# Gated delta rule on one NeuronCore: blocks ordered by token tiles instead of by head parity, one matrix product fewer per half, and other scale factors

## What was changed

- A round now holds the 16 blocks of four token tiles and all four heads, instead of those of all tiles and the heads of one parity. `inner` issues its matmuls in an order in which neighbouring ones use other row and column halves of the array.
- The scan starts from beta over the squared key length instead of from the inverse key length, and the second spread (`dbbc`) with its VectorE product (`dts`) is gone. The values are multiplied by the key length (`irk`) instead of by beta, which scales the unknowns. `lT` no longer shares its buffer with that product.
- The two rounds use the PSUM halves the other way round, so the key-key products of a round can be written before its scan has ended. The first level of the inversion, and the mask of the loop's first level on GpSimd, are done round by round.
- ScalarE: function tables are named ahead by `preload_act_table_set` (silu at the start, then one table for ln and exp, silu again); the decay's exponential, the last gate tile and the inverse query lengths stand elsewhere in its order. TensorE: the last gate product and the value projections stand elsewhere.
- The last level and `xbd` take the second round first and wait for all of `x` and of `xt` at once.

```diff
         rss = sb("rss", [P, 2, NT, HG])
-        rq, rk, beta = rss[:, 0, :, :], rss[:, 1, :, :], rden[:, 1, :, :]
+        irk = sb("irk", [P, NT, HG])
+        rq, rk2, beta = rss[:, 0, :, :], rss[:, 1, :, :], rden[:, 1, :, :]
         ea = sb("ea", [P, HG])
...
         dt = c.dk[:, :, :].rearrange("p k (a s) -> p (k a) s", s=S)
-        dts = sb("dts", [P, NB, S])
+        lT, aT = sb("lT", [P, NB, S]), dt
         lc = sb("ldiag", [P, NB, 32])
...
         xT = sb("xinvT", [P, NB, 32])
-        lT, aT = dts, dt
         bv = qkv[:, 0:4, :].rearrange("p a (t h n) -> p (a t) h n", h=HG, n=VD)
...
         def blk(t, hh):
-            return (hh % 2) * 16 + t * 2 + hh // 2
+            return 16 * (t // 4) + 8 * (hh % 2) + 2 * (t % 4) + hh // 2
...
             pool.wait_ge(z["rss"], 1)
-            pool.tensor_tensor(bk[:, :, :], beta, rk, ALU.mult).then_inc(z["bk"], 1)
+            pool.tensor_tensor(bk[:, :, :], beta, rk2, ALU.mult).then_inc(z["bk"], 1)
+            pool.wait_ge(z["bk"], 1)
             for r in range(2):
-                pool.tensor_tensor(irep[:, 16 * r:16 * r + 16, :].rearrange("p (t c) n -> p t c n", c=2),
-                                   i2[:, :].unsqueeze(1).unsqueeze(1).to_broadcast([P, NT, 2, S]),
-                                   rk.rearrange("p t (c r) -> p r t c", r=2)[:, r, :, :].unsqueeze(3).to_broadcast([P, NT, 2, S]),
-                                   ALU.mult).then_inc(z["irep"], 1)
-            pool.wait_ge(z["lc"], 2)
-            pool.tensor_tensor(lm[:, :, :], lc[:, :, :], mt[:, 1:2, :].to_broadcast([P, NB, 32]), ALU.mult).then_inc(z["lm"], 1)
+                pool.tensor_tensor(irep[:, 16 * r:16 * r + 16, :].rearrange("p (e a) n -> p e a n", e=2),
+                                   i2[:, :].unsqueeze(1).unsqueeze(1).to_broadcast([P, 2, 8, S]),
+                                   bk[:, 4 * r:4 * r + 4, :].rearrange("p t h -> p (t h)").rearrange("p (a e) -> p e a", e=2)
+                                   .unsqueeze(3).to_broadcast([P, 2, 8, S]), ALU.mult).then_inc(z["irep"], 1)
+            for r in range(2):
+                pool.wait_ge(z["lc"], r + 1)
+                pool.tensor_tensor(lm[:, 16 * r:16 * r + 16, :], lc[:, 16 * r:16 * r + 16, :],
+                                   mt[:, 1:2, :].to_broadcast([P, 16, 32]), ALU.mult).then_inc(z["lm"], 1)
             pool.wait_ge(z["ssq"], 1)
...
             def inverse_lengths(g, src):
...
                 act.wait_ge(z["lss"], 2 - g)
-                act.activation(rss[:, g, :, :], lss[:, g, :, :], ACT.Exp, scale=-0.5).then_inc(z["rss"], 1)
+                act.activation(rss[:, g, :, :], lss[:, g, :, :], ACT.Exp, scale=-1.0 if g else -0.5).then_inc(z["rss"], 1)
+
             def diagonal(r):
...
-            def factors_out(lv):
-                for g in range(4):
-                    act.wait_ge(z["y"], 4 * (lv - 1) + g + 1)
+            def factors_out(lv, order=range(4)):
+                for n, g in enumerate(order):
+                    act.wait_ge(z["y"], 4 * (lv - 1) + n + 1)
                     act.activation(octet(y, g), Y[g], ACT.Copy).then_inc(z["yout"], 1)
+            act.preload_act_table_set("silu_and_others")
             tap(0)
-            act.wait_ge(z["g"], 1)
-            act.activation(dec[:, :, :], sp[:, :, :], ACT.Exp, scale=-1.0).then_inc(z["dec"], 1)
             tap(1)
-            act.wait_ge(z["gproj"], 1)
-            act.activation(c.gate[:, NT - 1, :], bank[7], ACT.Copy).then_inc(z["graw"], 1)
             silu(0)
             squares(0)
             tap(2)
             silu(1)
             squares(1)
             tap(3)
+            act.preload_act_table_set("natural_log_exp_and_others")
             act.wait_ge(z["eps"], 2)
...
             inverse_lengths(1, by_head(bank[3]))
+            act.wait_ge(z["g"], 1)
+            act.activation(dec[:, :, :], sp[:, :, :], ACT.Exp, scale=-1.0).then_inc(z["dec"], 1)
+            act.activation(irk[:, :, :], lss[:, 1, :, :], ACT.Exp, scale=0.5).then_inc(z["irk"], 1)
+            act.wait_ge(z["gproj"], 1)
+            act.activation(c.gate[:, NT - 1, :], bank[0], ACT.Copy).then_inc(z["graw"], 1)
+            act.preload_act_table_set("silu_and_others")
             silu(2)
+            silu(3)
+            diagonal(0)
             tap(4)
-            silu(3)
             squares(2)
             squares(3)
+            silu(4)
             tap(5)
-            silu(4)
-            diagonal(0)
+            diagonal(1)
+            act.wait_ge(z["ssq"], 1)
+            rows_out(bank[2])
+            silu(5)
             tap(6)
-            silu(5)
-            diagonal(1)
+            act.wait_ge(z["lrt"], 2)
+            act.activation(lsum[:, :, :].rearrange("p t (c n) -> p t c n", c=2), by_head(bank[3]), ACT.Copy).then_inc(z["lsum"], 1)
             tap(7)
-            act.wait_ge(z["ssq"], 1)
-            rows_out(bank[0])
-            act.wait_ge(z["lrt"], 2)
-            act.activation(lsum[:, :, :].rearrange("p t (c n) -> p t c n", c=2), by_head(bank[1]), ACT.Copy).then_inc(z["lsum"], 1)
             factors_out(1)
             silu(6)
             silu(7)
...
             gates_out(6, NT)
-            factors_out(5)
+            act.preload_act_table_set("natural_log_exp_and_others")
+            act.wait_ge(z["lsum"], 1)
+            inverse_lengths(0, lsum[:, :, :].rearrange("p t (c n) -> p t c n", c=2))
+            act.preload_act_table_set("sqrt_and_others")
+            factors_out(5, (2, 3, 0, 1))
             act.wait_ge(z["bdz"], 4)
             act.wait_ge(z["xt"], 4 * (LEVELS - 1))
-            for r in range(2):
+            for r in (1, 0):
                 for q in range(4):
...
                     act.activation(xbd[r][rows, :, rows], xT[rows, 16 * r:16 * r + 16, :], ACT.Copy).then_inc(z["xbd"], 1)
-            act.wait_ge(z["lsum"], 1)
-            inverse_lengths(0, lsum[:, :, :].rearrange("p t (c n) -> p t c n", c=2))
-            act.preload_act_table_set("sqrt_and_others")
             act.wait_ge(z["gw"], NT)
...
             def decays(r):
...
                 dve.wait_ge(z["irep"], r + 1)
-                dve.tensor_tensor_scan(half(dt, r), ps[:, 0:1024], half(irep, r), 0.0, ALU.mult, ALU.add).then_inc(z["scan"], 1)
+                at = 1024 * (1 - r)
+                dve.tensor_tensor_scan(half(dt, r), ps[:, at:at + 1024], half(irep, r), 0.0, ALU.mult, ALU.add).then_inc(z["scan"], 1)
+
+            def weighted(r):
+                at = 1024 * r
                 dve.wait_ge(z["scan"], r + 1)
-                dve.wait_ge(z["dbbc"], r + 1)
-                dve.tensor_tensor(half(dts, r), half(dt, r), ps[:, 1024:2048], ALU.mult).then_inc(z["dts"], 1)
-
-            def weighted(r):
-                dve.wait_ge(z["dts"], r + 1)
                 dve.wait_ge(z["kk"], r + 1)
-                dve.tensor_tensor(half(lT, r), half(dts, r), ps[:, 0:1024], ALU.mult).then_inc(z["lT"], 1)
+                dve.tensor_tensor(half(lT, r), half(dt, r), ps[:, at:at + 1024], ALU.mult).then_inc(z["lT"], 1)
+
+            def attended(r):
+                at = 1024 * (1 - r)
+                dve.wait_ge(z["lT"], r + 1)
                 dve.wait_ge(z["kq"], r + 1)
-                dve.tensor_tensor(half(aT, r), half(dt, r), ps[:, 1024:2048], ALU.mult).then_inc(z["aT"], 1)
+                dve.tensor_tensor(half(aT, r), half(dt, r), ps[:, at:at + 1024], ALU.mult).then_inc(z["aT"], 1)
+
+            def first_level(r):
+                octo = slice(16 * r, 16 * r + 16)
+                dve.wait_ge(z["lc"], r + 1)
+                dve.tensor_tensor(xT[:, octo, :], lc[:, octo, :], mt[:, 0:1, :].to_broadcast([P, 16, 32]), ALU.mult
+                                  ).then_inc(z["xt0"], 1)
+                dve.wait_ge(z["xt0"], r + 1)
+                for g in (2 * r, 2 * r + 1):
+                    octo = slice(8 * g, 8 * g + 8)
+                    dve.tensor_tensor(xT[:, octo, :], mt[:, 5:6, :].to_broadcast([P, 8, 32]), xT[:, octo, :], ALU.subtract
+                                      ).then_inc(z["xt"], 1)
+                for g in (2 * r, 2 * r + 1):
+                    dve.wait_ge(z["xt"], g + 1)
+                    dve.transpose(octet(x_, g), octet(xT, g)).then_inc(z["x"], 1)
             for i in range(4):
                 conv(i)
-            for r in range(2):
-                decays(r)
-                conv(4 + r)
-                weighted(r)
+            decays(0)
+            weighted(0)
+            first_level(0)
+            attended(0)
+            conv(4)
+            decays(1)
+            weighted(1)
+            conv(5)
+            attended(1)
+            first_level(1)
+
             def mask_level(lv):
...
-            dve.wait_ge(z["lc"], 2)
-            dve.tensor_tensor(xT[:, :, :], lc[:, :, :], mt[:, 0:1, :].to_broadcast([P, NB, 32]), ALU.mult).then_inc(z["xt0"], 1)
-            dve.wait_ge(z["xt0"], 1)
-            for g in range(4):
-                octo = slice(8 * g, 8 * g + 8)
```

(109 more changed lines are left out.)

## The program it belongs to

```python
q = _causal_conv_silu(h @ Wq, conv_q_w).reshape(b, t, H, Kd)
k = _causal_conv_silu(h @ Wk, conv_k_w).reshape(b, t, H, Kd)
v = _causal_conv_silu(h @ Wv, conv_v_w).reshape(b, t, H, Vd)
q = _l2norm(q) * Kd ** (-0.5)
k = _l2norm(k)
g = -jnp.exp(A_log) * jax.nn.softplus(h @ Wa + dt_bias)
beta = jax.nn.sigmoid(h @ Wb)

def step(S, inp):
    q_t, k_t, v_t, g_t, b_t = inp
    S = S * jnp.exp(g_t)[..., None, None]
    kv = jnp.einsum('bhk,bhkv->bhv', k_t, S)
    delta = (v_t - kv) * b_t[..., None]
    S = S + k_t[..., :, None] * delta[..., None, :]
    o = jnp.einsum('bhk,bhkv->bhv', q_t, S)
    return (S, o)
...
o = _rmsnorm(o, o_norm_w) * jax.nn.silu(gate)
x = x + o.reshape(b, t, VAL_DIM) @ Wo
```

## The kernel as it stood

| | before |
|---|---|
| time, median of 3 | 707.71 us (707.33 to 709.63) |
| profiled execution: its time / its span | 709.67 / 707.9 us |
| TensorE matmul / weight load busy | 611.5 / 456.4 us |
| VectorE / ScalarE / GpSimd busy | 384.8 / 336.7 / 128.8 us |
| mean granted TensorE clock, share of full | 0.937 |
| 436.8 to 489.0 us: PE, DVE, ACT, POOL busy; clock | 49.39, 35.02, 29.97, 12.73; 0.94 |
| 489.0 to 530.0 us: PE, DVE, ACT, POOL busy; clock | 31.51, 29.95, 19.33, 25.66; 0.87 |
| 530.0 to 560.0 us: PE, DVE, ACT, POOL busy; clock | 27.21, 19.17, 17.98, 1.53; 0.89 |

### Its profile

How to read it: one execution, slowest core, us unless ns; L and a number is a source line. 1 busy time by engine, 2 the same in 40 slices (tenths; PEclk the granted TensorE clock), 3 DMA queues, 4 the chain that set the end, 5 groups by cost and what they waited for, 6 DMA issues and landing times. The chain is left out here.

```text
span 707.9 us, 20741 instructions
## 1 busy us (share of the span) xinstructions
PE 611.5 (86%) x8548; PEld 456.4 (64%) x8548; DVE 384.8 (54%) x912; ACT 336.7 (48%) x928; POOL 128.8 (18%) x191
## 2 busy tenths in 40 slices
PE   4779989999899999999477988998699895499995
PEld 2447766665466666666356765465689785498995
DVE  6426788885534445442347884877755874011111
ACT  1325655553444544544146763763367245144351
POOL 2002211001100000000142443323640112112111
PEclk9869999999999999999768999999799997799998
DMA  5950000001600000000040000000000005996010
GB/s 159 317 177 2 3 2 2 2 17 56 134 1 1 2 1 2 1 2 1 8 154 2 3 3 1 1 2 2 4 3 1 1 1 222 326 378 234 26 30 21
DMA packets 32717, 40.80 MB, mean 58 GB/s; under 512 B 8030, under 2 KB 27999, under 8 KB 32384
## 3 DMA queue, kind: packets, MB, share of 16 engines
q1 hardware_dynamic: 28672, 32.24, 14.0%
q0 software_dynamic: 1520, 4.38, 1.8%
q10 hardware_dynamic: 2448, 3.09, 1.5%
HBM read 35.33 MB, written 4.90 MB: 57 GB/s over the span
## 5 line engine op out<-in xcount | busy, mean ns | idle before, releaser
L391 ACT ACTIVATE a_pr<-a_bank,a_nms 128x160 f32<-128x160 f32 x128 | 49.2, 392 | 41.3 <-DVE a_nms L727 38.1
L2392 ACT ACTIVATE f_hb<-f_bank,cols 128x128 f32<-128x128 f32 x96 | 31.0, 368 | 58.9 <-PE f_bank L2503 38.5
L2503 PE MATMUL f_bank<-f_xts,f_w 128*128 x384 | 46.5, 280 | 10.2 <-ACT f_hb L2392 9.4
L2503 PEld LDWEIGHTS f_bank<-f_xts,f_w 128*128 128x128 f32 x384 | 46.1, 197 | 11.1 <-ACT f_hb L2392 9.6
L2513 PE MATMUL f_bank<-f_w,f_hb 128*128 128x256 f32 x192 | 45.6, 380 | 0.9 <-DVE f_yb L2472 0.9
L631 DVE TENSOR_REDUCE a_negmx<-a_bank 128x2 f32<-128x320 f32 x64 | 30.4, 475 | 23.0 <-PE a_bank L863 23.0
L2464 DVE TENSOR_SCALAR f_xts<-f_bank 128x256 f32 x12 | 5.1, 424 | 61.6 <-PE f_bank L2495 61.6
L2513 PEld LDWEIGHTS f_bank<-f_w,f_hb 128*128 128x128 f32 x192 | 34.6, 190 | 4.9 <-DVE f_yb L2472 1.0
L411 ACT ACTIVATE a_lnv<-ln_mv,a_eps 128x1 f32<-128x1 f32 (+1 forms) x26 | 7.7, 295 | 62.0 <-DVE ln_mv L553 61.9
L361 POOL TENSOR_TENSOR a_spr<-a_linv,a_hm 128x128 f32<-128x128 f32 x32 | 12.1, 400 | 124.2 <-DVE a_linv L680 111.4
L2066 PE MATMUL de_ps<-e_ht,e_wqkv 128*128 128x512 f32 x64 | 32.3, 658 | 1.4 <-DVE e_cv L1877 1.4
(11 more groups left out here) (392 smaller groups left out, 1483.5 us busy)
## 6 DMA issues: line engine op xcount, KB each, us to landing
f_w<-in_f_w SPq DMA_DIRECT2D x16, 1024.0 KB, 10.4
a_ct<-in_ctxt SPq DMA_DIRECT2D x15, 160.0 KB, 4.6
slots<-a_zero POOLq DMA_DIRECT2D x1, 2210.0 KB, 11.5
f_xs<-slots ACTq DMA_DIRECT2D x14, 130.0 KB, 4.2
rows<-in_rows SPq DMA_DIRECT2D x1, 1096.0 KB, 7.9
x<-in_x SPq DMA_DIRECT2D x2, 512.0 KB, 5.0
b_wq<-in_b_wq SPq DMA_DIRECT2D x1, 1024.0 KB, 6.2
b_wk<-in_b_wk SPq DMA_DIRECT2D x1, 1024.0 KB, 8.3
```

What stands on the lines that cost most here:

```text
L391: i = act.activation(pr[:, p, j, k, :], s_bank[j][:, k * KW:(k + 1) * KW], ACT.Exp, bias=nms[:, p, j, k:k + 1], accum_out=rsum[:, p, 2 * j ...
L2392: act.activation(hb[:, m, :], bank[m % 4][:, 0:P], ACT.Gelu, bias=c.col("f_b1", e * FC + m)).then_inc(z["act"], 1)
L2503: j = pe.matmul(bank[m % 4][:, 0:P], w1[:, e, kk, m * P:(m + 1) * P], xts[:, bass.ds(i % 2, 1), kk, :].rearrange("p b n -> p (b n)"), star ...
```

## A guess before measuring

Bound up to the inversion by a VectorE-TensorE handover, each multiply waiting for a spread or product. Head and middle 5.5, tail - 0.6 + 0.8, sum 5.7 us: from 707.7 to 702.0 us, between 699.0 and 705.5 us.

## On the chip

New time over old: 0.9915, so faster.

The changed kernel takes 705.03 us (median of 13, 702.72 to 709.13) against 710.13 us before in the same measurement (median of 13, 707.33 to 717.21): a ratio of 0.9915 as the record estimates it, 95% interval 0.989 to 0.994, that is 6.0 us (0.0085 x 710.13; 4.3 to 7.8 us by the interval). The two medians alone are 5.1 us apart. The forecast was 702.0 from 707.7 us, a ratio of 0.992.

The account below looks back on a forecast made before the run.

Parts of the forecast that it names:

- Head: 1.4 us earlier first scan: Stage's start: early silu load saves a 1.28 us load, moved gate product most of a 1.13 us wait; 1.4 us taken.
- Middle: two multiplies of 1.22 us and a wait of 3.41 us go, 5.9 us: Between first scan and loop: two multiplies and the wait for the second spread disappear, 5.9 us gained.
- Against it a wait of 2.54 us for the first diagonal: Middle, before the loop: VectorE now waits 2.54 us for the first round's diagonal, set against the 5.9 us.
- The second round's diagonal hides behind a convolution, 1.5 us, but TensorE opens the loop: Before the loop: hiding that diagonal frees about 1.5 us more, but TensorE, after its last projection, sets the loop's opening.
- The loop opens near 489.0 us, behind a last projection of 5.40 us: Inversion loop's start: near 489.0 instead of 494.47 us, after TensorE's 5.40 us projection; head and middle together give 5.5 us.
- The loop's pauses stay, the later levels are unchanged: Inversion loop: first-pass pauses with nothing to wait for, 2.12 us once, stay; later levels unchanged.
- Tail: 0.6 us lost to the query lengths ahead of the last evictions: Inversion's last level: inverse query lengths moved ahead of it delay its evictions, about 0.6 us lost.
- Tail: 0.8 us won by table loads that no longer end at 535.96 us: After the last level: table loads no longer stand before the evictions of the applied values, about 0.8 us won.
- The other side, about 710 us by a lower clock: Projections and loop levels: idler TensorE's clock falls longer, stretching them by over 5.7 us, about 710 us; slower 0.05.

## Looking back

### Why the prediction came out right

The time was forecast to fall from 707.7 to 702.0 us, by 0.8%, and fell by 0.85% (0.9915, 0.989 to 0.994); the medians went from 710.13 to 705.03 us. The mechanism was right: the delta rule's middle was a handover between VectorE and TensorE, and the main cause of the gain is the deleted second spread with its product. With these taken out alone of the kernel before, everything else left, the inversion's loop opened 6.82 us earlier, out of 7.47 us in the full change, and the kernel took 0.9868 of the time before (0.9828 to 0.9908). The regrouping by tiles with the reordered head adds 0.65 us at that point and 0.59 us at the stage's end in the traces, too little to be seen in the times. What the regrouping gives with the second spread kept wasn't run.

- *Head: 1.4 us earlier first scan.* The first scan came 2.25 us earlier. Right in direction, too small by 0.85 us: before, three table loads of 1.28 us stood in ScalarE's order ahead of the inverse key lengths (at 448.73, 457.08 and 458.68 us), after only one (at 454.67 us), the silu load having moved into idle time and one table serving both the logarithm and the exponential. The prediction counted the first of these and not the load between logarithm and exponential. What the prediction took as a gain by itself is none: with the head's order alone on the kernel before, the time was 0.9997 (0.9968 to 1.0027) and the loop opened 0.9 us later, because TensorE's queue (decay spread, a 3.70 us projection, second spread) started 0.88 us later; about half of that, 0.48 us, came from the gate product, which in that run lay in the spread's part of PSUM. With the second product gone and the head reordered, but rounds still by parity, the first key products waited 4.66 us behind 7.13 us of projections. In the changed kernel the key products are written before the scan ends, so that an earlier scan can pay; no run has the regrouping without the head's order, so how their 0.65 us split isn't shown.
- *Middle: two multiplies of 1.22 us and a wait of 3.41 us go, 5.9 us.* Right; measured alone it was 6.82 us at the loop. The sum left out the wait of 0.73 us in the first round, which went too, and the next one, for the key products, which fell from 0.72 to 0.37 us.
- *Against it a wait of 2.54 us for the first diagonal.* Right: 2.61 us. It puts off the second round: TensorE waits 1.70 and 0.39 us for VectorE ahead of that round's products. From first scan to loop the changed kernel needs 26.73 us where the parity order with the product gone needs 25.02 us, which gives back most of what the head wins. That the wait is the cause is read from these rows; no run took it out.
- *The second round's diagonal hides behind a convolution, 1.5 us, but TensorE opens the loop.* Right: VectorE's wait of 1.48 us for it is gone, the first level is ready at 484.82 us, 2.2 us ahead of the loop, and TensorE opens the loop without waiting, where it had waited 1.14 us for VectorE before.
- *The loop opens near 489.0 us, behind a last projection of 5.40 us.* It opened at 487.02 us. The projection started at 483.50 us, where the forecast puts it (489.0 - 5.40 = 483.6 us). The mis-sized term is its length: it took 3.60 us, at a granted clock of 1.00 over 478.5 to 487.0 us. Before, TensorE had idled 1.39 us ahead of it and the clock was 0.82 over 486.0 to 494.5 us. The duration of a row was carried over to a place where the idle time that goes with it had been removed.
- *The loop's pauses stay, the later levels are unchanged.* Right: pauses of 1.80, 2.23 and 1.84 us in the first pass, 12.74 us from the first pass to the second against 12.53 us, and 6.35 us from there to the third against 6.16 us.
- *Tail: 0.6 us lost to the query lengths ahead of the last evictions.* The loss was there, 1.12 us from the start of the loop's third pass to the transposes (17.25 against 16.13 us), but the runs don't bear out that cause. With the query lengths put back behind, the evictions came 0.88 us earlier and the transposes not at all. What the prediction left out is that the last level now waits for all of `x` at once: its first product waits 0.64 us and comes 0.6 to 0.7 us later in all four profiles of the changed tail, and no such wait stands in the four with the tail as before. The rest, 0.40 us, goes with TensorE's clock: it was 0.71 and 0.70 over the last level in the changed kernel's two profiles, 0.75 with the lengths late, 1.00 before; where it was 1.00 with the changed tail, in a run with another order of the key products, the last level took 5.01 us against 5.90 us in the changed kernel and 5.50 us before. No run took the wait out, and why the clock fell in three profiles of this tail and not in the fourth isn't shown.
- *Tail: 0.8 us won by table loads that no longer end at 535.96 us.* Nothing was won. Before, the first two evictions then ran back to back (1.11 us for both), and from the third on each waited 0.30 us for TensorE, as all do after the change: ScalarE had caught up. The third starts at 537.38 us before and 531.41 us after, 5.97 us apart, much as the transposes are (5.93 us).
- *The other side, about 710 us by a lower clock.* The granted clock did fall in the last level (0.71), but over the last projections it rose (1.00 against 0.82), and they took less time, not more.

Forecast were 5.5 us at the loop's opening and 0.2 us more in the tail; measured were 7.5 us at the opening, 7.0 us at the third pass, 5.9 us at the transposes and 5.35 us at the stage's end. So the sum of 5.7 us was right in part by luck: it was 2.0 us too little at the opening, and behind it 2.1 us were lost where 0.2 us were to be won. In the two traces the expert stage, the same code, then took 1.2 us more (120.96 against 119.73 us); in the eight profiles it took 119.7 to 121.0 us, whichever kernel ran, and why is open.

The page "TensorE: Matmul & The Clock Gate" of the Trainium skill says, in "The mechanism" of its part on packing, that a weight load overlaps running matmuls only where the row group differs; a sentence ahead of it also has a load to the background weight buffer pulled ahead, which no run here can tell. By the row group alone the key products of the kernel before, whose rows stayed the same through a round, should have run like those with eight in a row in one quarter. They didn't, and the measurement decides: with the same rows and another column half every second matmul the 256 records took 8.1 us, with rows and columns both changing 7.6 us, with neither for eight in a row 13.5 us. What it is that overlaps when the column half alone changes isn't shown.

### What to carry to other kernels

Look for factors that can be folded into the start of a scan or into the unknowns: one product less in a chain that hands over between two engines saved its own time and the wait for its operand. Before a gain at the head of such a chain is counted, follow what the other engine has queued ahead of the next operand; here a scan that started 1.8 us earlier came to nothing, since that queue started 0.88 us later. And when a wait is removed, don't carry over the length of the matmul that followed it, since that length may be the lower clock's.

### What the runs showed of the hardware

- Matmuls of 64x64 in one and the same quarter of the array, eight in a row, take 53 ns for each record (13.5 us / 256), against 30 ns with another quarter each time and 32 ns with another column half every second matmul.
- The same first 32 projection records of the stage took 13.98 or 15.68 us with the same code, in profiles whose stage started between 436.87 and 441.40 us: the granted clock at a stage's start differs from profile to profile (0.89 over these records in the changed kernel, 1.00 with the head alone reordered), and 1.70 us with it.
- A change of function table cost ScalarE the load's 1.28 us and nothing that shows beside it: before, a copy ended at 457.06 us, the load stood at 457.08 us, and the next activation started at 458.37 us as its input was there. The page "ScalarE: Activation LUTs" of the Trainium skill, in "What ACT_TABLE_LOAD costs", gives 1.28 us for the load, which agrees, and a drain of about 1.38 us on top, which this trace doesn't show.
